# An audio tower: the attention numerator with its operands swapped on TensorE

**Profiler page.** The page is one execution under the profiler, slowest core; times in us unless marked ns, Lnnn a source line. Parts: engine busy times, 40 slices in busy tenths (PEclk is TensorE's granted clock), DMA queues, the critical chain, the costliest instruction groups (busy, mean ns, idle before and its releaser), DMA issues. The chain is left out here.

```text
span 741.7 us, 19968 instructions
## 1 busy us (share of the span) xinstructions
PE 681.3 (92%) x5460; PEld 563.2 (76%) x5460; DVE 570.5 (77%) x1808; ACT 504.4 (68%) x1569; POOL 249.3 (34%) x445
## 2 busy tenths in 40 slices
PE   5997688999999999999999838999999999999996
PEld 2653247888888888888888726788888888888885
DVE  2599877888888888888884357888888888888753
ACT  4898146776677667767776315777777777777764
POOL 2234214433443433344334143333333333333220
PEclk9999559999999999999999959999999999999999
DMA  5420000000000000000000000000000000000001
GB/s 130 102 52 3 1 0 2 2 0 0 0 0 0 0 0 0 0 0 0 0 0 2 1 0 2 17 22 22 21 21 21 22 24 21 21 21 21 27 27 32
DMA packets 19823, 11.83 MB, mean 16 GB/s; under 512 B 10222, under 2 KB 19496, under 8 KB 19788
## 3 DMA queue, kind: packets, MB, share of 16 engines
q1 hardware_dynamic: 18848, 11.23, 5.6%
q10 hardware_dynamic: 940, 0.17, 0.1%
HBM read 5.15 MB, written 6.14 MB: 15 GB/s over the span
## 5 line engine op out<-in xcount | busy, mean ns | idle before, releaser
L906 POOL TENSOR_TENSOR kl<-kf,kh 125x768 f16<-125x768 f32 x64 | 105.2, 1643 | 181.9 <-ACT kh L789 181.9
L827 DVE TENSOR_REDUCE mx_all<-bank 125x384 f32 (+1 forms) x128 | 65.4, 552 | 37.6 <-PE bank L658 36.0
L742 PEld LDWEIGHTS bank<-cbd,qf 128*125 128x125 f32 x768 | 91.6, 189 | 0.0
L742 PE MATMUL bank<-cbd,qf 128*125 128x30 f32 x768 | 89.1, 265 | 0.0
L1139 ACT ACTIVATE f_prob<-bank,f_nmax 125x125 f32<-125x125 f32 x192 | 67.4, 361 | 18.5 <-DVE f_nmax L1219 18.5
L1315 POOL TENSOR_TENSOR f_rstd<-f_vare,neg_half 125x1 f32<-125x1 f32 x64 | 35.6, 556 | 127.4 <-DVE f_vare L1225 127.4
L812 ACT ACTIVATE rnT<-bank 84x250 f32<-84x250 f32 x64 | 24.1, 376 | 68.1 <-PE bank L755 68.1
L827 DVE TENSOR_REDUCE mxk<-bank 125x6 f32<-125x384 f32 x128 | 65.4, 553 | 3.3 <-PE bank L658 1.6
L789 ACT ACTIVATE kh<-bank 125x384 f16<-125x384 f32 x128 | 65.0, 508 | 0.0
L789 ACT ACTIVATE kf<-bank 125x384 f32<-125x384 f32 x128 | 63.5, 496 | 0.3 <-PE bank L677 0.3
L798 ACT ACTIVATE qf<-bank 128x375 f32<-128x375 f32 x128 | 55.4, 482 | 10.6 <-PE bank L729 6.0
(11 more groups left out here) (216 smaller groups left out, 2085.3 us busy)
## 6 DMA issues: line engine op xcount, KB each, us to landing
out<-h_all SPq DMA_DIRECT2D x64, 93.8 KB
xg<-in_x SPq DMA_DIRECT2D x16, 195.3 KB
f_w<-in_f_w SPq DMA_DIRECT2D x1, 304.0 KB
f_w<-in_f_w SPq DMA_DIRECT2D x2, 152.0 KB
wqk_a<-in_wq SPq DMA_DIRECT2D x1, 144.0 KB
wqk_a<-in_wk SPq DMA_DIRECT2D x1, 144.0 KB
wv_a<-in_wv SPq DMA_DIRECT2D x1, 144.0 KB
projb<-in_projb SPq DMA_DIRECT2D x1, 144.0 KB
```

The lines of the kernel that those rows point to most:

```text
L742: last = nc.tensor.matmul(B_R[0:S, n * 2 * R1:(n + 1) * 2 * R1], q[:, n, :], c[:, n, :, :].rearrange("p w r -> p (w r)"), start=False, sto ...
L827: nc.vector.reduce_max(mx_all[:, t, c * HH:(c + 1) * HH] if c < 2 else mxk[:, j, (c - 2) * HH:(c - 1) * HH], B_M[c % 2][0:S, 0:HALF].rearr ...
L906: nc.gpsimd.tensor_tensor(kl[(j - KQ) % 2][:, :], kf[(j - KQ) % 2][:, :], kh[(j - KQ) % 2][:, :], ALU.subtract).then_inc(g["kl"], 1)
```

**Old kernel.**

| | before |
|---|---|
| time, median of 3 runs | 775.6 us (754.57 to 1033.77) |
| time of the profiled execution | 743.52 us |
| its span | 741.7 us |
| TensorE (PE) busy | 681.3 us, 92% |
| VectorE (DVE) busy | 570.5 us, 77% |
| ScalarE (ACT) busy | 504.4 us, 68% |
| GpSimd (POOL) busy | 249.3 us, 34% |
| attention's steady stage, about | 150 to 380 us from the span's start |

**Computes.**

```python
h = tokens(x)                       # (64, 125, 192), from 13 mfcc + bias
x = layernorm(h)
q, k, v = split_heads(x @ Wq), split_heads(x @ Wk), split_heads(x @ Wv)
# softmax_kernel: ratio * (exp(data_dash - diag - stab) + EPS), EPS = 1e-4
qp = softmax_kernel(q, proj, is_query=True)     # (B, 12, S, 64)
kp = softmax_kernel(k, proj, is_query=False)
k_sum = jnp.sum(kp, axis=2)
d_inv = 1.0 / jnp.einsum('bhsm,bhm->bhs', qp, k_sum)
ctx = jnp.einsum('bhsm,bhsd->bhmd', kp, v)
out = jnp.einsum('bhsm,bhmd,bhs->bhsd', qp, ctx, d_inv)
h = h + out.transpose(0, 2, 1, 3).reshape(B, S, DIM) @ Wo
h = h + ffn(layernorm(h))
```

**Patch.** The numerator was a matmul with the query features stationary (128 x 125) and the context moving (30 columns), six of them, ahead of them one matmul of ones with the whole context, which put in the added 1. Now the context is stationary, padded to 32 columns (RP), and the features move (125 columns); four pairs write to four different groups of 32 partitions of the PSUM bank, and the last two to the next 125 columns. The added 1 is put onto the features by GpSimd. The result is transposed, so ScalarE copies it to SBUF (nT) and TensorE transposes it back (two transposes of 128 x 125), into the other half of the same bank, ahead of the division. Division, second transpose and projection now all lie in one step (BK = 10). The order within a step changes too.

```diff
-    cbd = [sb(f"cbd{i}", [128, HH, 2, R1]) for i in range(2)]
+    cbd = [sb(f"cbd{i}", [128, HH, RP]) for i in range(2)]
+    nT = [sb(f"nT{i}", [128, 2, S]) for i in range(2)]
...
-    Z, KQ, CT, NU, TR, PR = 6, 7, 8, 9, 10, 11
+    NB = 256
+    Z, KQ, CT, NU, BK = 6, 7, 8, 9, 10
...
@@ TensorE, in a step: dash 0, dash 1, (raw: now later), keys, then
+                b = t - BK
+                if there(b, BATCH):
+                    pe.wait_ge(a["nT"], b + 1)
+                    for n in range(2):
+                        last = nc.tensor.transpose(B_R[0:S, NB + n * 128:NB + (n + 1) * 128], nT[(j - BK) % 2][:, n, :], ident[:, :])
+                    last.then_inc(p["back"], 1)
...
@@ TensorE, after the context matmuls, dash 2, dash 3 and raw
+                    pe.wait_ge(d["rn"], b + 1)
+                    for n in range(2):
+                        last = nc.tensor.transpose(B_R[0:HH * NY, NB + n * S:NB + (n + 1) * S],
+                                                   rn[(j - BK) % 2][:, n * HH * NY:(n + 1) * HH * NY], ident[0:S, 0:S])
+                    last.then_inc(p["rnT"], 1)
...
@@ TensorE, after the query matmuls (eq) and z
+                    pe.wait_ge(a["rnT"], b + 1)
+                    pe.wait_ge(a["sq"], t + 1 if there(t, BATCH) else BATCH)
...
+                    for n in range(2):
+                        last = nc.tensor.matmul(B_RAW[0:S, 0:DIM], rnT[(j - BK) % 2][:, n, :], w_vo[:, n, :],
+                                                start=(n == 0), stop=(n == 1))
+                    last.then_inc(p["proj"], 1)
                 b = t - NU
                 if there(b, BATCH):
                     pe.wait_ge(d["cbd"], b + 1)
-                    pe.wait_ge(a["eq"], 2 * b + 2)
+                    pe.wait_ge(g["q1"], b + 1)
                     if due(b):
-                        pe.wait_ge(d["num"], b)
-                    c, q = cbd[(j - NU) % 2], qf[(j - NU) % 4]
-                    nc.tensor.matmul(B_R[0:S, 0:HH * 2 * R1], ones[:, 0:S], c[:, :, :, :].rearrange("p n w r -> p (n w r)"),
-                                     start=True, stop=False, skip_group_check=True)
+                        pe.wait_ge(a["rnT"], b)
                     for n in range(HH):
-                        last = nc.tensor.matmul(B_R[0:S, n * 2 * R1:(n + 1) * 2 * R1], q[:, n, :],
-                                                c[:, n, :, :].rearrange("p w r -> p (w r)"), start=False,
-                                                stop=(n == HH - 1), skip_group_check=True)
+                        c, q = RP * (n % 4), n // 4
+                        last = nc.tensor.matmul(B_R[c:c + RP, q * S:(q + 1) * S], cbd[(j - NU) % 2][:, n, :],
+                                                qf[(j - NU) % 4][:, n, :], start=True, stop=True)
                     last.then_inc(p["num"], 1)
...
@@ ScalarE: nT first in the step, then the keys' exponentials, rnT, sq, the queries' exponentials, z
+                    act.wait_ge(p["num"], b + 1)
...
+                    nc.scalar.activation(nT[(j - BK) % 2][:, :, :], B_R[:, 0:2 * S].rearrange("p (n s) -> p n s", n=2),
+                                         ACT.Copy).then_inc(a["nT"], 1)
...
@@ GpSimd
+                b = t - KQ - 1
+                if there(b, BATCH):
+                    q = qf[(j - KQ - 1) % 4]
+                    with apart(pool, 2 * b + 2) as count:
+                        pool.wait_ge(a["eq"], 1)
+                        pool.wait_ge(a["eq"], count)
+                    nc.gpsimd.tensor_scalar(q[:, :, :], q[:, :, :], 1.0, None, ALU.add).then_inc(g["q1"], 1)
```

More of the change, by code:

```diff
@@ L615, in attention @@
     w_raw, w_q0, w_qe, w_ke, w_vo = v["w_raw"], v["w_q0"], v["w_qe"], v["w_ke"], v["w_vo"]
-    h_all, zt_all, ysT_all, yk_all, onesb, bd = (v[n] for n in ("h_all", "zt_all", "ysT_all", "yk_all", "onesb", "bd"))
+    h_all, zt_all, ysT_all, yk_all, onesb = (v[n] for n in ("h_all", "zt_all", "ysT_all", "yk_all", "onesb"))
     f16 = mybir.dt.float16
@@ L619, in attention @@
     R1 = NY + 1
+    RP = 32
     mx_all = sb("mx_all", [S, BATCH, HEADS])
@@ L638, in attention @@
     rnT = [sb(f"rnT{i}", [HH * NY, 2, S]) for i in range(2)]
-    names = ["raw", "dash", "mxT", "stab", "z", "ek", "eq", "ctx", "num", "numT", "proj"]
+    names = ["raw", "dash", "mxT", "stab", "z", "ek", "eq", "ctx", "num", "back", "rnT", "proj"]
     p = {n: sem(f"p_{n}") for n in names}
-    a = {n: sem(f"a_{n}") for n in ("sq", "ek", "eq", "z", "numT")}
-    d = {n: sem(f"d_{n}") for n in ("dg", "max", "stab", "off", "cbd", "rden", "num", "h")}
-    g = {n: sem(f"g_{n}") for n in ("kl", "off", "zero")}
+    a = {n: sem(f"a_{n}") for n in ("sq", "ek", "eq", "z", "nT", "rnT")}
+    d = {n: sem(f"d_{n}") for n in ("clear", "dg", "max", "stab", "off", "cbd", "rden", "rn", "h")}
+    g = {n: sem(f"g_{n}") for n in ("kl", "q1", "off", "zero")}
     B_RAW, B_M, B_X, B_T, B_C, B_R = bank[0], bank[1:3], bank[3:5], bank[5], bank[6], bank[7]
-    Z, KQ, CT, NU, TR, PR = 6, 7, 8, 9, 10, 11
+    NB = 256
+    Z, KQ, CT, NU, BK = 6, 7, 8, 9, 10
     with nc.Block() as block:
@@ L652, in _ @@
             pe.wait_ge(g["zero"], 2)
+            pe.wait_ge(d["clear"], 1)
             def dash(t, c):
@@ L664, in step @@
                     dash(t, 1)
[L665 to L670, removed]
                 b = t - KQ
@@ L682, in step @@
                     pe.wait_ge(g["kl"], b + 1)
-                    if due(b - 2):
-                        pe.wait_ge(a["numT"], b - 2)
+                    if due(b):
+                        pe.wait_ge(d["cbd"], b)
                     y = yk_all[:, bass.ds(b, 1), :, :].rearrange("p b r n -> p b (r n)")
@@ L693, in step @@
                     last.then_inc(p["ctx"], 1)
[L694 to L703, removed]
                 if there(t, BATCH):
@@ L706, in step @@
                     dash(t, 3)
+                    if due(t):
+                        pe.wait_ge(a["sq"], t)
+                    if due(t - BK):
+                        pe.wait_ge(d["h"], t - BK)
+                    nc.tensor.matmul(B_RAW[0:S, 0:2 * DIM], ysT_all[:, t, :], w_raw[:, :], start=True, stop=True)\
+                        .then_inc(p["raw"], 1)
+                b = t - BK
+                if there(b, BATCH):
[4 more added lines that the diff above has]
+                    last.then_inc(p["rnT"], 1)
+                b = t - KQ
+                if there(b, BATCH):
+                    for half in range(2):
+                        pe.wait_ge(a["ek"], 2 * b + 1 + half)
+                        for n in range(3):
+                            f = (3 * half + n) * 128
+                            last = nc.tensor.matmul(B_X[half][:, n * S:(n + 1) * S], w_qe[:, f:f + 128],
+                                                    zT[(j - KQ) % 2][:, 0, :], start=True, stop=True)
+                        last.then_inc(p["eq"], 1)
                 b = t - Z
@@ L722, in step @@
                     last.then_inc(p["z"], 1)
-                b = t - KQ
+                b = t - BK
                 if there(b, BATCH):
[L725 to L731, removed]
+                    pe.wait_ge(a["rnT"], b + 1)
+                    pe.wait_ge(a["sq"], t + 1 if there(t, BATCH) else BATCH)
+                    if due(b):
+                        pe.wait_ge(d["h"], b)
+                    for n in range(2):
+                        last = nc.tensor.matmul(B_RAW[0:S, 0:DIM], rnT[(j - BK) % 2][:, n, :], w_vo[:, n, :],
+                                                start=(n == 0), stop=(n == 1))
+                    last.then_inc(p["proj"], 1)
                 b = t - NU
@@ L771, in step @@
                         .then_inc(p["stab"], 1)
-            pipeline(pe, step, BATCH, 4, PR, peel=PR + 1)
+            pipeline(pe, step, BATCH, 4, BK, peel=BK + 1)
         @block.scalar
         def _(act):
+            act.wait_ge(d["clear"], 1)
             def step(t, j, i):
[L777 to L781, removed]
+                b = t - BK
+                if there(b, BATCH):
+                    act.wait_ge(p["num"], b + 1)
+                    if due(b - 1):
+                        act.wait_ge(p["back"], b - 1)
+                    nc.scalar.activation(nT[(j - BK) % 2][:, :, :], B_R[:, 0:2 * S].rearrange("p (n s) -> p n s", n=2),
+                                         ACT.Copy).then_inc(a["nT"], 1)
                 b = t - KQ
@@ L791, in step @@
                         last.then_inc(a["ek"], 1)
+                b = t - BK
+                if there(b, BATCH):
+                    act.wait_ge(p["rnT"], b + 1)
+                    if due(b - 1):
+                        act.wait_ge(p["proj"], b - 1)
+                    nc.scalar.activation(rnT[(j - BK) % 2][:, :, :], B_R[0:HH * NY, NB:NB + 2 * S].rearrange("p (n s) -> p n s", n=2),
+                                         ACT.Copy).then_inc(a["rnT"], 1)
+                if there(t, BATCH):
+                    act.wait_ge(p["raw"], t + 1)
+                    if due(t - 1):
```

(40 more changed lines are left out.)

**After the run.** Slower: a run takes 1.4% more time than it did.

The changed kernel takes 762.5 us, median of 9 (760.57 to 764.11), where the kernel before took 754.9, median of 10 (744.15 to 1033.77). The ratio of the fast executions alone, which of the kernel before are the seven from 744.15 to 754.88 us, is 1.0143 with a 95% interval of 1.0093 to 1.0193: slower by about 1.4%, where 4% faster had been forecast. The kernel before scatters (743.5 to 755 in most runs, some above), and its mean granted clock does so with it: beside the experiments it took 744.0 us at 0.958 and 753.4 us at 0.943. Its profiled execution is one of the short ones, so the two traces differ by 19 us where the medians differ by 8. Where in the span the clock falls in its longer executions, and why, isn't found.

What follows compares the result with a forecast made beforehand. TensorE was taken to bound attention's steady stage, then VectorE. Steps falling from about 4.9 to 4.45 us save 0.45 us times some 60, 27 us, from executions of 744 to 755 us: 724 us, range 698 to 765.

Steps and rivals of the forecast that it cites:

- the new chain within a step: Attention's steady step: numerator, copy, keys' exponentials, second copy, square, projection, numerator, estimated at about 4 us.
- A step was forecast at 4.45 us: Attention's steady stage: a step comes down from about 4.9 us to about 4.45 us.
- TensorE set the pace before: Attention's steady stage before the change: TensorE busy 49.92 of 50 us, VectorE 42.48, ScalarE 35.82.
- The column groups: New numerator on TensorE: four column groups run side by side, two rounds, 0.5 to 0.6 us.
- The two transposes back: Numerator's way back on TensorE: costs about as much as today's two transposes, under 0.39 us.
- GpSimd's pass over 750 elements: GpSimd in attention, 62% free: the pass costs less than its 1.64 us subtraction over 768 elements.
- VectorE as the next bound: Attention's step after TensorE's saving: VectorE, with no new work, needs 85% of 4.9 us, 4.2 us.
- the 27 us forecast: Total saving in attention: 0.45 us a step times some 60 steps, 27 us.
- The rival named: Numerator tiles run serially, TensorE 1.6 + 0.35 us, chain 5.2 us, kernel about 765; slower by over 2%: chance 0.17.

**Why the prediction was wrong.**

The forecast was 724 us (698 to 765), faster by about 4%. Measured were 762.5 us, inside the range near its upper end, and 1.4% slower than before (interval 0.9 to 1.9%).

**The main cause.** The change also put division, second transpose, projection and residual add into one step, and set raw scores and square late in it. With that the engines' queues form a ring that closes once a step: residual add, sum of squares and maxima, reciprocal and division on VectorE, second transpose on TensorE, its copy and the square on ScalarE, projection on TensorE, residual add. From the projection to the maxima a second way leads over TensorE, through the numerator and the next scores; in a plain step the two ways end together, and in the steps with the stabiliser the maxima wait for the scores. A plain step takes 4.76 us by the ring, and the mean full step 5.23 us instead of 4.95, with no engine full: TensorE went from 49.92 busy us of 50 to 44.05. With the same new numerator put into the old stages and order, the kernel took 732.4 us: the new order costs 30 us, 22 of them in the 51 full steps. With the old numerator in the new order it took 838.5 us, 86 us above the kernel before; 22 of these are four places in which TensorE's granted clock fell to 0.50. And with the wait for the square alone taken out of the ring (the projection in another PSUM bank) it took 748.1 us. So the square's place holds 14 of the 30 us; how the other 16 divide among the other changes of place was not tested one by one.

**The step that failed** is the sentence on the new chain within a step, "numerator, copy, keys' exponentials, second copy, square, projection, numerator", about 4 us. Apart from the projection and the numerator it went through ScalarE alone. It left out that the second copy waits for the division, that the division stands in VectorE's queue behind the residual add of the step before and the maxima, and that these wait for the last projection and for the scores behind the numerator. That is the ring of 4.76 us, and 5.7 us in the two steps of four that hold the stabiliser. A step was forecast at 4.45 us and took 5.23: 0.78 us times 51 full steps is 40 us, about the 38 us between forecast and time.

**What held.** TensorE set the pace before. The column groups do run side by side: the six matmuls, twelve instructions of 0.27 us each, took 0.55 us from start to start, forecast 0.5 to 0.6, in place of 1.58. The Trainium skill (TensorEngine Tiling (Array Packing), Key Properties) states that tiles work independently; this trace agrees, with its 0.55 us for work that one after the other was estimated at 1.5 to 1.7 us. The two transposes back took about 0.22 us of TensorE (245.59 to the next start at 245.81), under the 0.39 us allowed.

**What was too small but harmless.** GpSimd's pass over 750 elements takes 2.09 us, where I said less than 1.64. With the pass taken away the kernel took 762.2 us, the same.

**What was forecast too high even with the ring open.** VectorE as the next bound was right, but not at 4.45 us a step: with the new numerator in the old order a step takes 4.79 us, 0.16 us less than before, with VectorE busy 46.15 us of 50, or 4.42 us a step, and waiting in the stabiliser's steps. So of the 27 us forecast, the old order gives 21 by the medians (753.4 to 732.4), and only 11 between the spans of the two traces (741.7 and 730.6), as the trace of the kernel before is of a short execution at the higher mean clock.

**The rival named**, tiles that run one after the other with 765 us, has nearly the measured time and another cause: the tiles do run together. That the time fell on its side is no evidence for it, and that the range, whose upper end is this rival's 765 us, holds the time is luck.

**What to carry to other kernels.**

In a software pipeline over in-order queues, a gain on the busiest engine is worth what the next bound leaves, and the next bound may be no engine but a ring: for each wait in a step, ask what stands ahead of the awaited instruction in its own queue, and follow that back until it reaches the same instruction of the step before. The sum of that ring is the step, whatever the busy shares say; the sign in a trace is that several waits occur in each step and no engine is full. When a faster part comes with a new order, measure the part in the old order first: here the part alone was worth 2.5% and the new order took more than that back. Here a later stage number for the projection opened no ring, as its place in the queue stayed (5.23 us a step both ways); with one wait fewer the step fell to 4.94 us, and with the old places to 4.79.

**What the hardware showed that was not expected.**

Around each block of 32-column matmuls TensorE's weight loads stand still with no releaser in the profile. The groups by shape in the window 200 to 340 us of the changed kernel hold it once ahead of the block and, for the next scores, after it:

```profile
L751 PEld LDWEIGHTS bank<-qf,cbd 128*32 128x32 f32 x324 | 9.7, 108 | 6.1 <-issue 6.1
...
L657 PEld LDWEIGHTS bank<-w_q,ysT_all 84*125 x54 | 5.1, 134 | 5.3 <-issue 5.0
```

6.1 us in 27 steps is 0.23 us a step, and the gap behind the block is 0.19 us in a plain step. The Trainium skill (TensorEngine Tiling (Array Packing), Key Properties) says that "Changing tiling mode (not just tile) drains the TensorE"; the gap ahead of the block agrees. That it is the drain was not tested by itself; with the gaps the kernel still gained in the old order.

VectorE can be held by GpSimd. With the new numerator in the old order, a VectorE instruction over 96 elements that reads and writes SBUF takes 0.69 us in the median of 16, 1.31 us at most, against a median of 0.20 us and 0.79 at most in the changed kernel, and 0.20 at most with GpSimd's pass taken away. In the case shown it ends when GpSimd's pass does, at 249.83 against 249.77 us (VectorE's timeline, then GpSimd's):

```profile
249.14 0.69 DVE L862 TENSOR_SCALAR off<-dg_all 125x96 f32 x1
```
```profile
247.67 2.10 POOL L922 TENSOR_SCALAR qf<-qf 128x750 f32<-128x750 f32 x1
```

The Trainium skill (SBUF — State Buffer, SBUF: two separate sides) tells of a port pair that VectorE, in some forms of instruction, and GpSimd take as an exclusive lock for a whole instruction; this pair of rows agrees. Here it costs 0.5 us once in four steps, and VectorE's reductions show none of it, neither the maxima from PSUM (553 ns before and after) nor the sum of squares from SBUF (543 ns), which also ran beside the pass.

With the old numerator in the new order the granted clock fell to 0.50 within full steps, the lower of the two levels (1.2 GHz of 2.4), right after a window in which TensorE was busy 6.10 of 7 us at 0.96. The changed kernel, with TensorE busy 44.05 us of 50, kept 1.00 there. What tells the two apart stays open.
